# Two routing groups for the expert layer, and another order of loads and matmuls ahead of the attention

### What does this kernel compute?

```python
def attention(x):                       # per core: L 2048, D 1024, 16 heads of 64, 4 key groups
    q, k, v = heads(x @ Wq + bq), heads(x @ Wk + bk), heads(x @ Wv + bv)
    q, k = rope(q), rope(k)
    mask = |i - j| <= 256 or i is global or j is global     # 4 global positions
    return softmax(q @ k.T / 8 + mask) @ v @ Wo + bo

def experts(x):                         # 8 experts of 1024 x 1024, the best 2 for each token
    w, sel = top_k(x @ gate_w.T, 2);  w = softmax(w)
    return sum over the two choices of w * (x @ expert_w[sel].T)

x = layernorm(x + attention(x))
x = layernorm(x + experts(x))
```

### What was edited?

- The tokens are routed in two groups: token tiles 0 to 8 get 25 slot tiles and token tiles 9 to 15 get 21, 46 in all in place of 39. Each group has its own `x1s` and `ys` tensor.
- The first group's ranks, slots and indices are worked out beside attention steps 28 to 31. The second group's gate, ranks and indices are worked out beside the expert matmuls of the first group (`BESIDE`).
- The results of token tiles 0 to 8 are gathered, summed, normalised and written beside the expert matmuls of the second group (`SUM_AT`); those of tiles 9 to 15 follow after the last expert matmul, each with buffers of its own.
- The output projections of tiles 12 to 15 go through the two work buffers, without their transposes and gate in between; three loads of experts, in place of four, are issued ahead of the layernorm of tile 11.
- Ahead of the attention, keys and values come first in TensorE's order and the global positions after them; their rope values come by a gather of 4 rows in place of the 1 MB table; the other rope tables are loaded in four parts. ScalarE reads the projected keys and the first queries with their bias from PSUM, and VectorE reads the values with theirs. The four sums over the global queries' values are written to four groups of partitions.

```diff
+GROUPS = ((0, 9, 25, 0), (9, 7, 21, 25))
+TA = GROUPS[0][1]
+NSA, NSB = GROUPS[0][2], GROUPS[1][2]
+NS = NSA + NSB
+BESIDE = {1: ("t", 12), 2: ("g", 12), 3: ("t", 13), 4: ("g", 13), 5: ("t", 14), 6: ("g", 14),
+          7: ("t", 15), 8: ("g", 15), 10: ("rk", 1), 14: ("ix", 1)}
+SUM_AT = {2: 0, 4: 1, 6: 2, 8: 3, 10: 4, 12: 5, 14: 6, 16: 7, 18: 8}
...
+    def first_rows(t):
+        if t >= TA:
+            return YG[2 * (t - TA)][:]
+        return AT[:, 1024 * (t - 1):1024 * t] if t > 0 else YP[0][:]
+    def second_rows(t):
+        return YG[2 * (t - TA) + 1][:] if t >= TA else YP[(t + 1) % 2][:]
+    def sums_of(t):
+        return ZB[t - TA][:] if t >= TA else ZA[t % 3][:]
...
+        rope_chunk(0)
+        e.dma_start(BVB[:], bvb_d[:]).then_inc(s_bvb, 16)
+        e.wait_ge(s_x[0], 16)
+        rope_chunk(1)
+        e.wait_ge(s_x[1], 16)
         e.dma_start(VGZ[:], vg_d[:]).then_inc(s_vz, 16)
+        e.wait_ge(s_wq, 16)
+        rope_chunk(2)
+        e.wait_ge(s_x[2], 16)
+        rope_chunk(3)
+        e.wait_ge(s_x[3], 16)
         e.dma_start(BOB[:], bob_d[:]).then_inc(s_bo, 16)
...
+        for g, (_, _, ns, a0) in enumerate(GROUPS):
+            for j in range(ns):
+                e.wait_ge(s_yr, a0 + j + 1)
+                e.dma_start(y_d[g][128 * j:128 * (j + 1), :], YB[(a0 + j) % 2][:]).then_inc(s_yd[(a0 + j) % 2], 16)
+                if g == 1 and j - 1 in SUM_AT and SUM_AT[j - 1] > 0:
+                    t = SUM_AT[j - 1] - 1
+                    out_rows(t, s_out[t % 3])
...
+        rows_first(WV[:], wv_d[:, :], 256).then_inc(s_wv, 16)
+        e.dma_start(BRB[:], bv_d[:, :]).then_inc(s_bv, 16)
+        x_chunk(1)
         e.iota(ZR[:, :], [[1, 2048]], base=0, channel_multiplier=0,
                allow_small_or_imprecise_dtypes=True).then_inc(s_iota, 1)
         e.wait_ge(s_gi, 16)
         e.indirect_dma_start(G4F[0:4, 0:1024], None, xstd[:, :],
                              IndirectOffsetOnAxis(ap=GPI[:], axis=0)).then_inc(s_xg, 16)
-        rows_first(WV[:], wv_d[:, :], 256).then_inc(s_wv, 16)
-        e.dma_start(BRB[:], bv_d[:, :]).then_inc(s_bv, 16)
-        x_chunk(1)
+        e.indirect_dma_start(T4[0:4, 0:256], None, tt_d[:, :],
+                             IndirectOffsetOnAxis(ap=GPI[:], axis=0)).then_inc(s_tt, 16)
...
+        index_known(0)
+        e.wait_ge(s_x1d[0], 16 * TA)
+        b, turn = TURN["o", NT - 1, 1]
+        e.wait_ge(s_wf[b], turn + 1)
+        for a in range(NSA):
             gather_rows(a)
+        index_known(1)
+        e.wait_ge(s_x1d[1], 16 * (NT - TA))
+        for j in range(NSB):
+            gather_rows(NSA + j)
+            if j - 3 == 1:
+                e.wait_ge(s_yd[0], 16 * ((NSA + 1) // 2))
+                e.wait_ge(s_yd[1], 16 * (NSA // 2))
+                gather_results(0)
+            if j - 3 in SUM_AT:
+                t = SUM_AT[j - 3] + 1
+                if t < TA:
+                    e.wait_ge(s_z1, t)
+                    if t > 1:
+                        e.wait_ge(s_z, t - 1)
+                    gather_results(t)
         e.wait_ge(s_y, NS)
-        e.wait_ge(s_yd[0], 16 * (NS // 2 + 1))
+        e.wait_ge(s_yd[0], 16 * ((NS + 1) // 2))
         e.wait_ge(s_yd[1], 16 * (NS // 2))
-        for t in range(NT):
-            if t >= 4:
-                e.wait_ge(s_z, t - 3)
-            for k, dst in ((0, Y1[t % 4]), (1, Y2[t % 4])):
-                col = R_SI + 16 * k + t
-                e.indirect_dma_start(dst[:], None, y_d[:, :],
-                                     IndirectOffsetOnAxis(ap=RI[:, col:col + 1], axis=0)
-                                     ).then_inc(s_yg[t % 4], 16)
+        for t in range(TA, NT):
+            gather_results(t)
...
+        e.wait_ge(s_wk, 16)
+        e.wait_ge(s_x[0], 16)
+        keys(0)
+        e.wait_ge(s_wv, 16)
+        values(0)
+        e.wait_ge(s_x[1], 16)
+        keys(1)
+        values(1)
+        e.wait_ge(s_gs, 2)
         for ci in range(NC):
             i = e.matmul(pv_b[0][:, 4 * ci:4 * (ci + 1)], G4B[0:4, 128 * ci:128 * (ci + 1)], ident[0:4, 0:4],
                          start=True, stop=True)
         pg.tick(i)
-        e.wait_ge(s_gs, 2)
         e.wait_ge(s_tt, 16)
-        for k in range(2):
-            for t in range(NT):
-                i = e.matmul(pv_b[1][:, 4 * k:4 * (k + 1)], TT[:, 256 * t + 128 * k:256 * t + 128 * (k + 1)],
-                             EQT[:, 4 * t:4 * (t + 1)], start=(t == 0), stop=(t == NT - 1))
+        for j in range(2):
+            i = e.matmul(pv_b[1][:, 4 * j:4 * (j + 1)], T4[0:4, 128 * j:128 * (j + 1)], ident[0:4, 0:4],
+                         start=True, stop=True)
         pg.tick(i)
-        e.wait_ge(s_wk, 16)
-        e.wait_ge(s_x[0], 16)
-        e.wait_ge(s_wv, 16)
-        e.wait_ge(s_bv, 16)
-        keys_values(0)
-        e.wait_ge(s_x[1], 16)
-        keys_values(1)
         e.wait_ge(s_wq, 16)
-        for p in range(8):
-            queries(0, p)
         e.wait_ge(s_gs, 4)
         for kc in range(2):
             for ci in range(NC):
...
                 i = e.matmul(pv_b[0][:, 8 + 4 * p:12 + 4 * p], WQ[:, 1024 * ci + 128 * p:1024 * ci + 128 * (p + 1)],
                              XGC[:, 64 * ci:64 * ci + 4], start=(ci == 0), stop=(ci == NC - 1))
         pg.tick(i)
+        e.wait_ge(s_bv, 16)
         for ci in range(NC):
             e.matmul(pv_b[1][0:64, 0:256], XGC[:, 64 * ci:64 * (ci + 1)],
                      WV[:, 256 * ci:256 * (ci + 1)], start=(ci == 0), stop=False)
         pg.tick(e.matmul(pv_b[1][0:64, 0:256], CB[0:1, B_ONES:B_ONES + 64], BRB[0:1, :], start=False, stop=True))
-        for u in range(5):
-            scores(0, u)
+        for p in range(8):
+            queries(0, p)
...
+        scores(0, 0)
+        scores(0, 1)
         e.wait_ge(s_x[2], 16)
-        keys_values(2)
+        keys(2)
+        scores(0, 2)
+        scores(0, 3)
+        values(2)
+        scores(0, 4)
         e.wait_ge(s_x[3], 16)
-        keys_values(3)
+        keys(3)
+        values(3)
...
-        for g in range(4):
-            for t in range(NT):
+        for t in range(NT):
+            for g in range(4):
                 j = 512 * (g % 2) + 32 * t + 16 * (g // 2)
-                i = e.matmul(wk_b[b][64:80, 128 * g:128 * (g + 1)], EX[:, j:j + 16],
+                i = e.matmul(wk_b[b][32 * g:32 * g + 16, 0:128], EX[:, j:j + 16],
...
+            if i == 28:
+                ranks(0)
+        slot_tokens(0)
+        for t in range(12, NT):
+            project(t, 0)
+            project(t, 1)
+            if t == 12:
+                row_tile_transposes(11)
+            if t == 13:
+                gate(11)
...
+        def beside(a):
+            if a not in BESIDE:
+                return
+            kind, n = BESIDE[a]
+            if kind == "t":
+                row_tile_transposes(n)
+            if kind == "g":
+                gate(n)
+            if kind == "rk":
+                ranks(n)
+            if kind == "ix":
+                slot_tokens(n)
...
+            beside(a)
...
+        def raw_rows(n, key, bias, scale):
+            b, turn = TURN[key]
+            e.wait_ge(s_wf[b], turn + 1)
+            if n >= 2:
+                e.wait_ge(s_rawr, n - 1)
+            e.activation(RS[:, 512 * (n % 2):512 * (n % 2 + 1)], wk_b[b][:], AF.Identity,
+                         bias=bias, scale=scale).then_inc(s_wr[b], 1)
+        def raw_keys(c):
+            for kc in range(2):
+                n = 2 * c + kc if c < 2 else 8 + 2 * c + kc
+                raw_rows(n, ("k", kc, c), CF[:, C_BK + kc:C_BK + kc + 1], 1.0)
...
-        for ex in range(2, 6):
+        for ex in (2, 3, 5):
             converted_load(ex)
         rstd(RL, RL_ST + 8, 12)
-        for t in range(12, NT + 1):
-            if t < NT:
-                squares(t)
-            u = t - 1
-            e.wait_ge(s_tp, u - 10)
-            e.copy(XT[u % 2][:], mp_t[u % 2][:]).then_inc(s_xt, 1)
-            if t < NT:
-                rstd(RL, RL_ST + 8 * (t % 2), t + 1)
-        e.wait_ge(s_gr, 5)
-        e.wait_ge(s_x1, NT)
-        converted_load(6)
-        e.wait_ge(s_gd, 1)
-        e.activation(RF[:, R_EX:R_EX + 16], RF[:, R_D:R_D + 16], AF.Exp).then_inc(s_ge, 1)
-        e.wait_ge(s_ix, 1)
-        converted_load(7)
-        for a in range(NS):
+        b, turn = TURN["ix", 0]
+        e.wait_ge(s_wf[b], turn + 1)
+        converted_load(4)
+        for t in range(12, NT):
+            squares(t)
+            rstd(RL, RL_ST + 8 * (t % 2), t + 1)
...
+        for a in range(NSA):
+            results(a)
+            if a == 0:
+                e.wait_ge(s_x1, NT)
+                b, turn = TURN["g", 10]
+                e.wait_ge(s_wf[b], turn + 1)
+                converted_load(6)
+                converted_load(7)
+            if a == 11:
+                choice_exp(1)
+        for j in range(NSB):
+            t = SUM_AT.get(j)
+            if t is not None and t > 0:
+                rstd2(t - 1)
```

(194 more changed lines are left out.)

461 lines of the change are left out of this document (213 added, 248 removed).

### What does the profiler show before the change?

The page is one execution under the profiler, slowest core; times in us unless marked ns, Lnnn a source line. Parts: engine busy times, 40 slices in busy tenths (PEclk is TensorE's granted clock), DMA queues, the critical chain, the costliest instruction groups (busy, mean ns, idle before and its releaser), DMA issues.

```text
span 670.1 us, 9099 instructions; the slowest of 8 cores (660.2 to 670.1 us)
## 1 busy us (share of the span) xinstructions
PE 479.1 (71%) x3157; PEld 230.7 (34%) x3210; DVE 370.8 (55%) x780; ACT 321.2 (48%) x467; POOL 273.7 (41%) x271
## 2 busy tenths in 40 slices
PE   0078788887999999998887463349999999970000
PEld 0034355232444444333333232225555555530000
DVE  4277953657499879999556135812112111106785
ACT  0000214888688878887898133002222222224676
POOL 6000202567477767776677102032222222107770
PEclk9999998999999999999999767559999999995555
DMA  8999401566857669284551695364443444526996
GB/s 194 176 162 163 70 1 65 63 96 94 99 107 103 124 136 150 71 112 94 103 134 47 177 294 203 126 220 126 143 141 126 138 141 126 119 76 174 288 289 251
DMA packets 36546, 92.52 MB, mean 138 GB/s; under 512 B 3332, under 2 KB 9732, under 8 KB 35864
## 3 DMA queue, kind: packets, MB, share of 16 engines
q0 software_dynamic: 16768, 44.87, 39.5%
q1 hardware_dynamic: 13496, 34.50, 14.4%
q10 hardware_dynamic: 6240, 12.58, 6.2%
HBM read 95.36 MB, written 35.39 MB: 195 GB/s over the span
## 4 chain that ended last, share of the span: by engine, by line
PE 36%; DVE 31%; ACT 11%; DMA 10%; issue 5%; POOL 4%; ACTq 2%; another core or an unknown queue 1%; POOLq 0%; DVEq 0%
PE mp L827 20%; ACT ES L860 5%; DVE AT L1145 4%; DMA YC<-ys,RI 4%; DMA G4F<-xstd,GPI 4%; PE pv L596 3%; DVE RS L1043 3%; DVE QP L1048 3%; DVE RS L1045 3%; DVE RS L1042 3%; PE mp_t L810 3%; ACT LR L871 2%; ACTq L839 2%; DVE RS L1061 2%; DVE XP L1153 2%
## 5 line engine op out<-in xcount | busy, mean ns | idle before, releaser
L492 POOL TENSOR_TENSOR ES<-ES,CB 128x256 bf16<-128x256 bf16 (+1 forms) x160 | 143.9, 914 | 172.2 <-ACT ES L860 171.4
L860 ACT ACTIVATE ES<-sp 128x1024 bf16<-128x1024 f32 (+2 forms) x160 | 143.3, 956 | 52.7 <-PE sp L582 52.7
L827 PE MATMUL mp<-EW,XGT 128*128 x605 | 141.0, 382 | 1.3 <-issue 0.4
L947 ACT CAST YB<-mp 128x1024 bf16<-128x1024 f32 x39 | 39.5, 1012 | 140.3 <-PE mp L827 140.3
L1345 DVE COPY XGT<-mp_t 128x1024 bf16<-128x1024 bf16 x39 | 26.9, 691 | 129.9 <-PE mp_t L810 129.9
L596 PE MATMUL pv<-ES,VB 128*128 128x512 bf16 (+3 forms) x445 | 85.2, 309 | 15.0 <-DVE AT L1145 15.0
L512 POOL DMA_INDIRECT XG<-x1s,RI x39 | 37.0, 948 | 131.2 <-PE mp_t L810 103.6
L827 PEld LDWEIGHTS mp<-EW,XGT 128*128 128x128 bf16 x624 | 59.9, 98 | 66.3 <-issue 2.6
L563 PE MATMUL wb<-XB,WQ 128*128 128x512 bf16 x248 | 58.7, 380 | 9.3 <-DVE XT L1188 3.4
L1145 DVE TENSOR_TENSOR AT<-pv,LR 64x512 bf16<-64x512 f32 x64 | 43.9, 686 | 33.6 <-ACT LR L874 32.6
L582 PE MATMUL sp<-QP,KB 64*128 64x512 bf16 (+2 forms) x448 | 54.4, 309 | 3.1 <-ACT ES L860 3.1
(11 more groups left out here) (178 smaller groups left out, 637.0 us busy)
## 6 DMA issues: line engine op xcount, KB each, us to landing
ewb<-ewt POOLq DMA_DIRECT2D x6, 2048.0 KB, 20.7
EW<-ewb ACTq DMA_DIRECT2D x6, 2048.0 KB, 21.7
ys<-YB SPq DMA_DIRECT2D x39, 256.0 KB, 2.0
XR<-xstd SPq DMA_DIRECT2D x16, 512.0 KB, 7.2
out<-SC SPq DMA_DIRECT2D x16, 512.0 KB, 5.9
XB<-xfm POOLq DMA_DIRECT2D x4, 1024.0 KB, 42.0
x1s<-AT SPq DMA_DIRECT2D x16, 256.0 KB, 5.2
EW<-ewt POOLq DMA_DIRECT2D x2, 2048.0 KB, 20.0
```

Source lines behind the costliest of these rows:

```text
L492: e.tensor_tensor(v, v, m, ALU.mult).then_inc(s_mask, 1)
L827: i = e.matmul(mp[a % 2][:, 512 * half:512 * (half + 1)], XGT[a % 2][:, 128 * ci:128 * (ci + 1)], EW[:, DynSlice(v + (1024 * ci + 512 * ha ...
L860: e.activation(dst, src, AF.Exp).then_inc(s_sr[n % 2], 1)
L947: e.copy(YB[a % 2][:], mp[a % 2][:]).then_inc(s_yr, 1)
```

### What were the times without the change?

| | |
|---|---|
| time, median of 3 runs | 674.1 us (671.65 to 704.22) |
| the profiled execution: time, span of its slowest core | 672.67 us, 670.1 us |
| busy share PE, DVE, ACT, POOL | 71%, 55%, 48%, 41% |
| first exponentials of attention step 1 begin | 113.12 us |
| reading of the last attention results (L871) begins | 370.93 us |
| first expert matmul begins, last expert result is copied | 446.64 us, 599.50 us |
| bias step of one rotation on VectorE (L1053, L1061) | 0.67 us |

### What was predicted before the run?

The kernel was taken as bound stage by stage: head, attention, serial gap, TensorE-bound expert tiles, DMA-bound combine. Terms -35 + 39 - 34 - 12 + 2 = -40 take 674 to about 635 us, range 620 to 654.

### What happened to the run time?

The kernel now needs 1.2% less time.

The time after the change is 671.4 us in the median of four executions (663.37 to 679.55), against 672.9 us before (671.57 to 704.22). The ratio of after to before is 0.988, with a 95% interval of 0.984 to 0.992. By that ratio the kernel became 1.2% faster, where 6% had been forecast.

A forecast was written before the change was run, and what follows sets the result against it.

The forecast's parts named there:

- Head, forecast -12: Ahead of the attention: keys first, a shorter rotation and 1 MB less loaded were to save 12 us.
- Gap, forecast -35: Between attention and experts: routing, index and gate leave, so the first expert matmul starts at about 412, minus 35 us.
- Seven more tiles, forecast +27: Expert stretch, TensorE busy 39.79 of 40 us: seven more tiles at 3.9 us each add 27 us.
- Work put between the tiles and late loads, forecast +12: Expert stretch: transposes, gates, ranks and indices between tiles add about 8 us, later loads of experts 6 and 7 about 4.
- Nine go beside the second group's matmuls, where the DMA share is 0.43, so they fit: Combine: nine of 16 token tiles, about 4 us each, move beside the second group's expert matmuls, minus 34 us.
- its rival: Second group's experts: combine transfers slow every gather and store, 21 tiles take 5.8 us, not 3.9: +40, about 675 us.
- Combine, forecast -34, at 4 us a tile: After the experts: 70.6 us for 16 token tiles, about 4 each; nine moved away save 34 us.
- Attention, forecast +2: Attention: the routing placed beside steps 28 to 31 costs it 2 us.

### Why was the prediction wrong?

The direction was right and the size was not. Forecast were -40 us, and the spans show -7. The main cause of the measured outcome is this: the two routing groups, forecast to gain 28 us, earn nothing, and their largest miss is the combine of the first group's tokens, which was said to fit beside the second group's matmuls and costs TensorE 15.4 us there. On the cores whose TensorE clock was not held down for a long stretch, the kernel with the new head alone (the new order ahead of the attention) took 649.9 us, with the whole change 658.8, before it 666.3. The head gives 16.4 us, and the routing groups take 8.9 back. In them a gap (attention to first expert matmul) shorter by 31.1 us and a combine (after the last expert tile) shorter by 23.9 (55.0 together) stand against expert tiles that take 53.7 us longer and an attention that takes 9.0 us longer (62.7 together, so 7.7 lost by the stages of one execution of each kernel and 8.9 by all spans).

- **Head, forecast -12.** It was -14.5, and 649.9 against 666.3 with the head alone shows that nothing of it is lost later. The step holds. Of its reasons, the chain of waits shows that no rotation waits 23.5 us for the global rows any more, that the load of the query weights (40.87 us) now stands at that place, and that the 64 small matmuls went from 5.13 to 1.09 us; how the 14.5 us divide among them was not tried.
- **Gap, forecast -35.** It was -31.1, from 71.8 to 40.7 us. What was said to stay did stay: ScalarE's weight loads (6.03) and the rows of x (8.76), then one gather (5.99).
- **Seven more tiles, forecast +27.** The kernel before with seven plain tiles more took 27.2 us longer in its expert stretch. The step holds.
- **Work put between the tiles and late loads, forecast +12.** With the combine of the first nine token tiles left out, the expert stretch was 191.1 us, 11.1 over the 180.0 of 46 plain tiles. The size holds. Of its make-up one piece is plain, the second group's ranks and slots on VectorE. The chain of waits of the whole change (core 3):

```profile
453.65 0.30 DVE RF L1394
...
457.87 0.38 DVE EQB L1449
...
459.64 1.71 DVE BHB L1461 x10
461.35 0.61 DVE XGT L1543
...
462.09 4.02 PE mp L935 x9
```

  From 453.5 us on 20 small instructions, three for the tables and 14 for the rows, run one behind the other, ahead of the copy of columns (`XGT`) that the next tile needs, and TensorE waits 4.3 us; the next tile's 16 matmuls then take 3.0 us longer than usual, so this piece is worth about 7 of the 11 us.
- **"Nine go beside the second group's matmuls, where the DMA share is 0.43, so they fit": the step that failed most.** The room was read from the DMA engines' share alone, and the price was put at nothing. With the sums of the first nine token tiles left out, the expert stretch fell from 206.5 to 191.1 us: they cost TensorE 15.4 us. Of these it stood idle 11.2 us, 6.4 of them for gathered rows of x1 that came late, nearly all at the last tiles, and 2.6 for ScalarE's copies of results; the other 4.2 us are matmuls that took longer, at a granted clock of 0.97 in place of 1.00. The queue order on GpSimd makes 3 to 5 of the 15.4: gathers of results that wait for VectorE's sums stand ahead of gathers of x1 rows that TensorE needs, and with one gather of x1 rows moved ahead of them the stretch fell to 201.5 us, against 204.9 to 206.5 without the move. How much of the rest is the waiting of VectorE and GpSimd for each other and how much the DMA traffic was not settled. The forecast had named as its rival that transfers would slow every gather and store, so that each of the 21 tiles would take 5.8 us: it looked at the right stage, but its size was 2.6 times too large (40 against 15 us), and its cause is not shown, since the waits for rows fall on a few tiles and not on each.
- **Combine, forecast -34, at 4 us a tile.** It was -23.9. The 70.6 us after the last expert copy (4.4 for each of 16 tiles) had been counted as about 4 a tile, although some of it is the last store, the first gather and the last tile's way out. In the whole change, on core 3, 8.8 us pass from the last copy to the first sum and 5.6 from the end of the seventh tile's 4.36 us to the end of the span. With these 14.4 taken off, the 68.9 us of before leave 3.4 for each tile, so nine are worth 31 us (an estimate: the 14.4 are those of the kernel after). And the seven that stay got slower, 4.36 us each, since VectorE now works out a tile's variance before it begins the next tile's sum and so waits 1.22 us for ScalarE's squares. With the old order put back for these tiles the combine took 39.7 us in place of 45.0.
- **Attention, forecast +2.** It was +9.0. The forecast counted the first group's routing beside the last attention steps as nearly free. Between two readings of attention results nearly as much time passes as before, but for the last two intervals: compared on one core of each kernel, they went from 7.0 and 5.9 us to 11.3 and 11.8. The routing stands in VectorE's order ahead of the division that frees the results' PSUM for the next step's matmuls. With the slot tables (which slot tile each token-choice goes to) moved behind the last division the attention took 261.4 us in place of 266.6, the last interval was 5.9 again, and the gap grew by 1 us only. The other interval stayed at 11.3: there VectorE works out ranks and slots for 4.9 us ahead of the division. That these make the remaining 4 us is read from the trace and was not tried by itself.

The steps add up to the miss: -2.5 in the head, +7 in the attention, +4 in the gap, +15 in the experts and +10 in the combine are about 33 us, the distance from -40 to -7.

### What carries over to other kernels?

Splitting a stage to overlap its ends pays the padding of one more group at the full price of the busiest engine, here seven tiles at 3.9 us, so that price is set first against what the overlap can win. Room beside a busy engine is not a share of busy time: ask, on every in-order engine that feeds it (here GpSimd's gathers and VectorE's copies), what would stand ahead of the next item that it needs, and put the waiting work behind. When part of a repeated stage is to be removed, take its fixed beginning and end off before dividing by the number of rounds.

### What did the runs show of the hardware?

A GpSimd instruction can hold a VectorE instruction up for as long as it runs. The 18 rows of `BHA`, the first group's slot table, which VectorE writes beside attention steps 30 and 31, on core 3 of the whole change (duration in ns, min, median, max):

```profile
L1461 DVE TENSOR_SCALAR BHA<-CB,RF x18: 243/245/2382, 354.6 to 364.4; 128x128 bf16<-128x128 bf16 x18
```

and GpSimd at that time:

```profile
355.09 2.34 POOL L557 TENSOR_TENSOR XR<-XR,BOB 128x1024 f32<-128x1024 f32 x1
```

One of 18 equal rows took 2.38 us in place of 0.245, and GpSimd's addition, 2.34 us long, ran just then; the nine rows of that step took 3.98 us together, the nine of the next 1.55. In the same way an instruction on a single column (L1326) took up to 1.75 us in the layernorm of x1 and 0.16 in the last layernorm, where GpSimd adds nothing. The Trainium skill, in "SBUF — State Buffer", "SBUF: two separate sides", says that the port pair which the two engines share is an exclusive lock held for the whole instruction; this trace agrees, with 2.38 against 0.245 us. The nine rows that met the addition took 2.4 us longer than the other nine, and they stand in the chain of waits: on this core that is an estimate of how much of the slot tables' price beside the attention is this wait.

A short wait of TensorE also costs more than itself. After the 4.3 us for the second group's slots (457.8 to 462.1 us on core 3) the next tile's 16 matmuls took 6.43 us in place of 3.45. The granted clock had been 1.00 up to 457 us (the full level, 2.4 GHz), with TensorE always busy; it was 0.50 from 462 to 466 us (the half level, 1.2 GHz), 0.78 from 466 to 470, a mixture of the two, and 1.00 again from 470 to 480.
